# Layer 0 of a two-layer transformer block: Q's stack by three DMA bands and copies, and its parts in a new order

### Which function is being tuned?

```python
xn = layernorm(x)
q = (xn @ Wq).reshape(b, s, 32, 16); k, v = split(xn @ Wkv)      # one K and V head for all 32 heads
scores = einsum('bqhd,bkd->bhqk', q, k) * 16 ** -0.5
scores = where(causal, scores + slopes[h] * (pos_k - pos_q), -inf)
attn_out = einsum('bhqk,bkd->bqhd', softmax(scores), v) @ Wo
e = norm(xn, axis=-1); mask = e > 64                              # chooses 8-bit or 4-bit weights per row
ffn_out = where(mask, xn @ dequant(qweight, lut8).T, xn @ dequant(qweight, lut4).T) + bias
x = x + attn_out + ffn_out
```

### Which lines change?

- Q's bands: for queries 0 to 511 DMAs bring only bands 0, 1 and 6; VectorE copies bands 0 and 1 (32 partitions) to bands 2, 3 and to 4, 5, for eight heads by 512 queries at a time. For queries 512 to 1023 all seven bands still come by DMA, but these 28 transfers are issued after the maxima's rows of tile 0, ahead of `load_wo` and of the rows of tile 1. TensorE waits for them ahead of tile 2 instead of tile 1.
- `BANDS` is `{0: (0, 1, 6), 1: tuple(range(len(QPARTS)))}` and `EARLY_CODES` is 4.
- The parts are pipelined: ScalarE and VectorE begin the next Q before the last one's parts 1 and 2. K's first block is no longer followed at once by its stack. The projection of Q starts after the transposes of tiles 6 and 7. The squares and norms come after all parts.
- The first maxima: per four heads one mask matmul of 512 columns and four score matmuls into one bank, and one reduction to four maxima.
- The mask rows are made behind head group 0 of tile 0, the flag at the end of layer 0's attention.
- At head group 6 the `m_turn` comes after the second `m_scores` and after the group's `turn`; VectorE normalises before it splits the maxima.
- wol is made after 4 codes instead of 8.

```diff
@@ sync
-            for n in range(NQ):
+            def place_q(n):
                 qt, b = n % QT, n // QT
                 for part in range(3):
                     sp.wait_ge(kq_part[part], q_index(n) + 1)
-                    for r, taken in enumerate(QPARTS):
-                        if taken == part:
+                    for r in BANDS[b]:
+                        if QPARTS[r] == part:
                             sp.dma_start(qstack[HD0 * r:HD0 * (r + 1), 8 * qt:8 * qt + 8, b * BLK:(b + 1) * BLK],
                                          q_slot(part, n)).then_inc(q_placed[n], 16)
+            for n in range(QT):
+                place_q(n)
...
                 if t == 0:
+                    for n in range(QT, NQ):
+                        place_q(n)
                     load_wo()
@@ tensor
-            project_q(0)
             norm.tensor(nc, pe, range(EARLY, ST))
-            for n in range(1, QT):
+            for n in range(QT):
                 project_q(n)
             project_k(1)
+            project_q(QT)
...
+            def first_m_scores(hg):
+                if hg >= 4:
+                    pe.wait_ge(m_free, 4 * (hg - 2))
+                pe.matmul(ps[:, hg % 4, :].rearrange("p (h k) -> p h k", h=4), identb[:], masku[:].unsqueeze(1).to_broadcast([P, 4, P]),
+                          start=True, stop=False)
+                for j in range(4):
+                    last = pe.matmul(ps[:, hg % 4, j * P:(j + 1) * P], qstack[0:K_ROWS, 4 * hg + j, 0:P], kstack[0:K_ROWS, 0:P],
+                                     start=False, stop=j == 3)
+                last.then_inc(m_filled, 4)
...
-                    pe.wait_ge(head_done, HG0 * t - MORE)
+                    pe.wait_ge(head_done, HG0 * t - MORE + 1)
...
-                    side.insert(min(1, len(side)), lambda: m_turn(t + 1))
+                    turn_maxima = lambda: m_turn(t + 1)
+                    side.insert(min(2, len(side)), turn_maxima)
...
-                    after = steps.index(side[min(1, len(side) - 1)]) + 1 if turned_here else 3
-                    steps.insert(min(after, len(steps) - 1), lambda: turn(t, hg))
+                    at = min(3, len(steps) - 1, steps.index(turn_maxima) if turned_here else 3)
+                    steps.insert(at, lambda: turn(t, hg))
...
-                pe.wait_ge(m_split, 3 * min(t + (2 if isinstance(hg, int) and hg >= HG0 - MORE else 1), ST))
+                pe.wait_ge(m_split, 3 * min(t + (2 if isinstance(hg, int) and hg > HG0 - MORE else 1), ST))
@@ scalar, the parts
+            k_first(0)
+            norm.scalar_high(nc, act, range(EARLY, ST))
+            q_first(0)
+            k_second(0)
+            v_part(0)
+            for n in range(1, QT):
+                q_first(n)
+                q_second(n - 1)
+            k_first(1)
+            q_second(QT - 1)
+            v_part(1)
+            q_first(QT)
+            k_second(1)
...
+            for n in range(QT + 1, NQ):
+                q_first(n)
+                q_second(n - 1)
+            q_second(NQ - 1)
@@ vector, the parts
+            def copy_pairs(n):
+                dve.wait_ge(q_placed[n], placed(n))
+                for copy in (1, 2):
+                    nc.vector.tensor_copy(*pair_copy(n, copy)).then_inc(q_copied, 1)
+            k_rest(0)
+            for st in range(EARLY, ST):
+                norm.low(nc, dve, st)
+            q_rest(0)
+            k_third(0)
+            q_rest(1)
+            q_third(0)
+            k_stack(0)
+            q_rest(2)
+            q_third(1)
+            copy_pairs(0)
+            q_rest(3)
+            q_third(2)
+            copy_pairs(1)
+            k_rest(1)
+            q_third(3)
+            copy_pairs(2)
+            q_rest(4)
+            k_third(1)
+            k_stack(1)
+            copy_pairs(3)
+            for n in range(QT + 1, NQ):
+                q_rest(n)
+                q_third(n - 1)
+            q_third(NQ - 1)
...
+            for hg in range(HG0):
+                dve.wait_ge(m_filled, 4 * hg + 4)
+                nc.vector.tensor_reduce(negm[:, 0, 4 * hg:4 * hg + 4], ps[:, hg % 4, :].rearrange("p (h k) -> p h k", h=4),
+                                        AX.X, ALU.max, negate=True).then_inc(m_free, 4)
@@ vector, a head group
+                first = (0,) if turns_maxima(t, hg) else range(4)
                 if beside:
-                    maxima(*beside, (0,))
-                if turns_maxima(t, hg):
-                    split_max(t + 1)
-                if beside:
-                    maxima(*beside, (1, 2, 3))
+                    maxima(*beside, first)
                 if t or not (isinstance(hg, int) and hg == 0):
                     normalise(t, hg)
+                if turns_maxima(t, hg):
+                    if beside:
+                        maxima(*beside, (1,))
+                    split_max(t + 1)
+                    if beside:
+                        maxima(*beside, (2, 3))
@@ gpsimd
-            codes(0, CODES_L // 2)
+            codes(0, EARLY_CODES)
```

More of the change, by code:

```diff
@@ L121, in __init__, with low, vector @@
         self.high_ready, self.low_ready = sem("high_ready"), sem("low_ready")
-    def vector(self, nc, dve, arrived, meanwhile=lambda: None):
+    def low(self, nc, dve, st):
+        dve.wait_ge(self.turned, st + 1)
+        dve.wait_ge(self.high_ready, st + 1)
+        nc.vector.tensor_tensor(self.xtl[:, :, st * P:(st + 1) * P], self.bank(st).rearrange("p (c s) -> p c s", c=DT),
+                                self.xth[:, :, st * P:(st + 1) * P].bitcast(F32), ALU.subtract).then_inc(self.low_ready, 1)
+    def vector(self, nc, dve, arrived, meanwhile=lambda: None, lows=ST):
         step = Count(self.step)
@@ L158, in vector @@
             if st >= 2:
-                low(st - 2)
-        low(ST - 2)
-        low(ST - 1)
+                self.low(nc, dve, st - 2)
+        for st in range(ST - 2, lows):
+            self.low(nc, dve, st)
     def tensor(self, nc, pe, tiles):
@@ L172, in scalar_sqrt, with scalar_high @@
         nc.scalar.activation(self.sd[:], self.veps[:], ACT.Sqrt).then_inc(self.sd_ready, 1)
-    def scalar_high(self, nc, act):
-        for st in range(ST):
+    def scalar_high(self, nc, act, tiles=range(ST)):
+        for st in tiles:
             act.wait_ge(self.turned, st + 1)
@@ L313, in q_slot, with placed, pair_copy, stacked @@
             return qparts[part][:, n % QRING, :]
+        def placed(n):
+            return 16 * len(BANDS[n // QT])
         def slot_free(eng, n):
             if n >= QRING:
-                eng.wait_ge(q_placed[n - QRING], Q_PLACED)
+                eng.wait_ge(q_placed[n - QRING], placed(n - QRING))
+        def pair_copy(n, copy):
+            heads, cols = slice(8 * (n % QT), 8 * (n % QT) + 8), slice(n // QT * BLK, (n // QT + 1) * BLK)
+            return qstack[32 * copy:32 * copy + 32, heads, cols], qstack[0:32, heads, cols]
+        def stacked(eng, n):
+            eng.wait_ge(q_placed[n], placed(n))
+            if n < QT:
+                eng.wait_ge(q_copied, 2 * n + 2)
         def unit(t, hg, kt):
@@ L636, in q_two_parts, with k_first, v_part, q_first @@
-            def q_two_parts(n):
+            norm.scalar_high(nc, act, range(EARLY))
+            def k_first(b):
+                act.wait_ge(k_ps, b + 1)
+                nc.scalar.activation(kparts[0][:, b * BLK:(b + 1) * BLK], bank(b), ACT.Copy).then_inc(kq_part[0], 1)
+            def v_part(b):
+                act.wait_ge(kq_rest, k_index(b) + 1)
+                nc.scalar.activation(vrows[96:128, b * BLK:(b + 1) * BLK], ps[96:128, b, :], ACT.Copy).then_inc(v_rows, 1)
+            def q_first(n):
@@ L637, in q_two_parts, with second @@
                 act.wait_ge(q_ps, n + 1)
                 slot_free(act, n)
[L639 to L644, removed]
+                nc.scalar.activation(q_slot(0, n), q_bank(n), ACT.Copy, scale=HD0 ** -0.5).then_inc(kq_part[0], 1)
+            def second(n, out):
+                act.wait_ge(kq_rest, n + 1)
+                nc.scalar.activation(out, rest[:, n % 2, :], ACT.Copy).then_inc(kq_part[1], 1)
@@ new lines, in k_second, with q_second @@
+            def k_second(b):
+                second(k_index(b), kparts[1][:, b * BLK:(b + 1) * BLK])
+            def q_second(n):
+                second(q_index(n), q_slot(1, n))
+            k_first(0)
[9 more added lines that the diff above has]
+            v_part(1)
@@ L732, in _, with k_rest, k_third, k_stack @@
             nc.vector.tensor_tensor(nibble[:, 0:1], nibble[:, 0:1], nibble[:, 1:2], ALU.bitwise_or).then_inc(bit_step, 1)
-            def k_parts(b):
-                dve.wait_ge(k_ps, b + 1)
+            def k_rest(b):
+                take_rest(bank(b), 1.0, k_index(b), kparts[0][:, b * BLK:(b + 1) * BLK])
+            def k_third(b):
                 cols = slice(b * BLK, (b + 1) * BLK)
-                n = k_index(b)
-                parts(bank(b), 1.0, n, *(part[:, cols] for part in kparts))
```

(5 more changed lines are left out.)

83 lines of the change are left out of this document (31 added, 52 removed).

### What did one profiled run look like?

How to read it: one execution, slowest core, us unless ns; L and a number is a source line. 1 busy time by engine, 2 the same in 40 slices (tenths; PEclk the granted TensorE clock), 3 DMA queues, 4 the chain that set the end, 5 groups by cost and what they waited for, 6 DMA issues and landing times. The chain is left out here.

```text
span 1834.9 us, 33003 instructions
## 1 busy us (share of the span) xinstructions
PE 1685.9 (92%) x10983; PEld 1269.3 (69%) x10983; DVE 1112.8 (61%) x1967; ACT 717.7 (39%) x1514; POOL 812.4 (44%) x806
## 2 busy tenths in 40 slices
PE   5459989999888999999999999999999999979999
PEld 4323433334766887887887887887887887867887
DVE  5468767731486676676676676676676676643333
ACT  3325545566015514514515515515515515532121
POOL 4029999600065355354354354364354264224332
PEclk9779999999999999999999999999999999989999
DMA  6920000000020000000001000001001001011101
GB/s 123 117 46 2 2 1 2 2 2 13 1 73 25 17 18 25 18 18 26 16 18 30 12 18 30 13 18 30 12 18 30 13 18 53 1 41 54 51 18 46
DMA packets 38716, 49.09 MB, mean 27 GB/s; under 512 B 12373, under 2 KB 20789, under 8 KB 38565
## 3 DMA queue, kind: packets, MB, share of 16 engines
q1 hardware_dynamic: 38586, 47.21, 11.4%
HBM read 37.56 MB, written 2.10 MB: 22 GB/s over the span
## 5 line engine op out<-in xcount | busy, mean ns | idle before, releaser
L1463 DVE TENSOR_TENSOR ptnl<-ps,ptnh 128x512 fp32r<-128x512 f32 (+1 forms) x320 | 203.8, 637 | 136.0 <-ACT ptnh L1381 130.3
L1381 ACT ACTIVATE ptnh<-ps 128x512 fp32r<-128x512 f32 (+1 forms) x320 | 177.6, 555 | 268.6 <-PE ps L1307 265.4
L666 ACT ACTIVATE pt<-ps 128x512 f32<-128x512 f32 x288 | 171.8, 597 | 178.9 <-PE ps L479 90.4
L817 DVE TENSOR_REDUCE negm<-ps 128x128 f32 (+13 forms) x256 | 186.4, 754 | 83.8 <-PE ps L455 70.8
L71 PE MATMUL ps<-xth,wh 128*128 128x512 f32 (+1 forms) x560 | 225.3, 402 | 5.7 <-POOL wl L1924 4.1
L73 PE MATMUL ps<-xth,wl 128*128 128x512 f32 (+1 forms) x560 | 222.8, 398 | 0.0
L72 PE MATMUL ps<-xtl,wh 128*128 128x512 f32 (+1 forms) x560 | 222.7, 398 | 0.0
L1451 DVE TENSOR_REDUCE negm<-ps 128x1 f32<-128x768 f32 (+3 forms) x224 | 183.4, 819 | 34.8 <-PE ps L1285 32.1
L71 PE MATMUL ps<-ptnh,vh 128*128 128x256 f32 x576 | 183.9, 319 | 10.1 <-DVE ptnl L1463 9.6
L980 POOL TENSOR_SCALAR onehot<-idx,lutl 128x512 f32<-128x512 bf16 x64 | 128.0, 2000 | 98.8 <-DVEq L805 92.4
L73 PE MATMUL ps<-ptnh,vl 128*128 128x256 f32 x576 | 161.4, 280 | 0.0
(11 more groups left out here) (220 smaller groups left out, 3816.2 us busy)
## 6 DMA issues: line engine op xcount, KB each, us to landing
raw<-in_w SPq DMA_DIRECT2D x48, 256.0 KB, 2.6
raw<-in_wo SPq DMA_DIRECT2D x32, 256.0 KB, 2.6
qstack<-qpart SPq DMA_DIRECT2D x56, 128.0 KB, 15.5
raw<-in_gate_main SPq DMA_DIRECT2D x10, 256.0 KB, 2.6
raw<-in_up_main SPq DMA_DIRECT2D x10, 256.0 KB, 3.0
raw<-in_down_main SPq DMA_DIRECT2D x10, 256.0 KB, 2.6
resid<-in_x SPq DMA_DIRECT2D x4, 512.0 KB, 5.0
out<-resid SPq DMA_DIRECT2D x8, 256.0 KB, 2.0
```

What stands on the lines that cost most here:

```text
L666: nc.scalar.activation(pt[:, at, :], ps[:, TB[at], :], ACT.Exp).then_inc(exp_done, 1)
L817: nc.vector.tensor_reduce(negm[:, t % 2, bass.ds(h, 1)], ps[:, m_bank(t, j):m_bank(t, j) + 4 // m_slots(t), :].rearrange("p b c -> p (b c) ...
L1381: nc.scalar.activation(ptnh[:, i % PT_RING, 0:w], ps[:, b, 0:w], ACT.Copy).then_inc(high_ready, 1)
L1463: nc.vector.tensor_tensor(ptnl[:, i % PT_RING, 0:w], ps[:, b, 0:w], ptnh[:, i % PT_RING, 0:w].bitcast(F32), ALU.subtract).then_inc(low_rea ...
```

### How fast was the old version?

| | us |
|---|---|
| median of 3 runs (1832.8 to 1837.31) | 1836.81 |
| the profiled execution | 1836.73 |
| its span, first to last instruction | 1834.9 |
| TensorE, VectorE, ScalarE, GpSimd busy | 1685.9, 1112.8, 717.7, 812.4 |

### What was expected?

Start bound by bytes queued before mrows and the chain to the split, then TensorE with waits; -20.7 + 2.2 - 15 - 0.5 - 9.2 + 0.4 = -42.8 from median 1836.81 gives 1794 us, range 1788 to 1800 (0.62).

### Faster or slower?

Change in run time: -2.2%.

| kernel | median us | lowest to highest | runs | ratio to before, 95% interval |
|---|---|---|---|---|
| before | 1834.8 | 1831.72 to 1837.31 | 4 | |
| changed | 1794.7 | 1790.65 to 1799.31 | 4 | 0.9777 [0.9759, 0.9796] |

The change takes 40 us off, and 36 in a repeat with another chip (e9). The profiled execution of the changed kernel took 1796.58 us (span 1794.7), against 1836.73 before.

The account below looks back on a forecast made before the run.

Parts of the forecast that it names:

- Part 1: Start, Q's bands and pipelined parts: eight pair copies at 1.18 us, landing waits about nothing, last part ends at 61.5.
- Rival B: Pair copies slower: at 2.3 us each 1803 us in all, at 5.5 us each 1829; chance 0.12.
- Part 2: First maxima, four heads to a bank: reductions 0.686 us, split near 70 instead of 84.3, first t_scores 73.2 against 102.35.
- Part 3: Second half's 28 transfers queue before tile 1's mrows: some 9 of 29 us given back, tile 1 starts 20.7 us sooner.
- The cold start: TensorE at half clock after the new wait at tile 1: +2.2 us.
- Rival A: Tile 1 isn't held, transfers drain sooner or beside wo and mrows: 9 + 2.2 us more off, 1783; chance 0.10.
- 435 GB/s: The skill's SBUF-to-SBUF rate, set against the rows' 121: a band in 0.3 us, 28 in 8.4, no tile 1 wait.
- Part 4: Turns at head group 6: new order removes waits for the split, -15 us, bounds -19 and -6; tile 6 another -0.5.
- 19.1 - 3 - 1.7: Turns at head group 6: five waits with clock losses 19.1 us, less new waits some 3 and one cold start kept.
- with 1.7 each for the clock: Turns at head group 6: half clock behind each of five split waits costs 1.7 us, raising 10.6 to 19.1.
- Part 5: wol after 4 codes, done at 156 before tile 4: removes a 6.60 us TensorE wait and 2.6 of low clock, -9.2.
- Part 6: Flag at the end of layer 0's attention: one more TensorE transpose and one small VectorE reduction, +0.4 us.

Follow-up runs that it names:

- e9: The changed kernel itself, unedited, run again with a second profile on a third chip: 1800.76 us, ratio 0.9790.
- e8: Against the changed kernel, each VectorE pair copy made twice, eight copies more: 1801.77 us, ratio 0.9825.
- e1: Against the changed kernel, the last group's seven second-half bands and load_wo issued behind tile 1's mrows: 1789.24 us, ratio 0.9753.
- e2: Against the changed kernel, the second half's 28 bands issued in front of tile 0's mrows, as before the change: 1801.75 us, ratio 0.9816.
- e4: Against the changed kernel, the old order of the turns at head group 6 alone: 1803.58 us, ratio 0.9822.
- e5: Against the changed kernel, wol made after 8 codes instead of 4: 1803.69 us, ratio 0.9832.
- e3: Against the changed kernel, all seven bands by DMA for the first half too, without the eight VectorE copies: 1798.80 us, ratio 0.9798.

### Why was the prediction right?

The time was forecast at 1794.0 and came out at 1794.7. That it came so near is luck in part: the repeat, e9, has 1800.76, just above the range of 1788 to 1800, and the median of all nine runs of the changed kernel is 1799.3, just inside it. Layer 0 gave more than forecast, 46.25 us against 42.8: tile 1 started 23.3 sooner (forecast 20.7), the cold stretch behind that took 2.7 (2.2), and the rest gave 25.6 (24.3). The unchanged stretch behind, which had no term, took 6.2 back. The mechanism doesn't rest on these two errors: its steps were tried one by one, but for the pipelined parts.

- **Part 1** held: copies 1.18 forecast, 1.24 measured; waits for landings "about nothing", 0.57; last part 61.5 forecast, 60.8 measured. e8 shows that added copies are on the path one for one. Rival B is out; half of its 5.5 us at one element a cycle would be 2.75 and not 2.3, which changes nothing in that.
- **Part 2** held: split at 70 forecast, 67.7 measured. A reduction of four heads takes (2.04 + 3.21) / 8 = 0.66 us, at the row's end of the bounds (0.686), not a quarter more. First t_scores 73.2 forecast, 72.04 measured.
- **Part 3** held in kind: "some 9 us" of new wait, 8.57 measured, by e1 and e2 the queue's. Start of tile 1 at 110.7 forecast, 108.17 measured: the bands were through near 103.5 instead of 105.3, and Wo, for which 4.4 us of moving were allowed behind them, took under 3 (below). The cold start was put at 2.2 and took 2.7, counted as the lengthening of the stretch from tile 1's start to its first m_scores of head group 6; in e9 that is 1.8. Rival A is out: tile 1 was held. The 435 GB/s that the Trainium skill (DMA: Bandwidth & Descriptors, section Bandwidth) gives for 16 ports together was set against this step as the rate of a single band; here the bands moved at 117 GB/s, far below that ceiling.
- **Part 4** held roughly in size, -15.5 against 12.5 by e4, but not in make-up. Its own terms, 19.1 - 3 - 1.7, add up to 14.4 and not 15. The term "with 1.7 each for the clock" was wrong: in e4 the clock fell behind three waits of six, by unequal amounts, and cost 5.8 us in all. And a wait that I had not named took part of it back: tile 2's first t_scores stand 2.51 us for mrows, because the maxima's turn now comes later and the rows with it. I had worked out who waits for the normalise, but not who waits for the later split.
- **Part 5** was right: -9.2 against 9.6 by e5. Parts 4 and 5 measured one at a time make 22.1 of the first stretch's 25.6; the other 3.5 were not taken apart.
- **Part 6** (+0.4) is too small to be told from the rest.

### What carries over to other kernels?

Here a short transfer waited for what was issued ahead of it on its queue: TensorE stood 15.61 us for it in e2, 8.57 in the changed kernel, 2.28 in e1. So ask of each bulk transfer which small one stands behind it; moving bulk behind the small one paid (e2), and putting some of it off to a later gap paid again in layer 0 (e1). When a DMA is replaced by copies, count the buffers too: e3 lost 11 us not by the queue's length alone but by a ring of slots that the queue emptied late. And when a late stage is measured to a few microseconds, measure its unchanged neighbours as well: here they varied by more than some of the changes were worth.

### What was not expected of the hardware?

**One queue, two rates.** The view of the DMA traffic of the changed kernel from 90 to 110 us, in slices of 0.5 us:

```profile
GB/s 139 115 125 113 105 113 102 131 106 139 115 125 113 105 127 96 125 117 143 107 102 117 105 137 111 160 100 225 377 381 385 389 141 3 0 0 0 0 33 0
```

The bands, each to 16 partitions, go at some 117 GB/s until 103.5 us; then Wo's 1 MB on the same queue goes at 377 to 389. The bound of 117 is thus the bands' own and not the queue's. Whether it lies in the 16 partitions or in something else that sets the bands apart wasn't tried.

**The length of a wait doesn't say whether the clock falls.** Behind 2.51 us (tile 2 of the changed kernel) and 2.44 us (e4, tile 4) it stays at 1.00; behind 2.12 and 1.39 us (e4, tiles 2 and 1) it is 0.50 and 0.66. A price per wait, as I used in part 4, is an average over such cases.
